# Ranking of tokens: the lane one-hot made in four parts, one index product moved to ScalarE, gather buffers cleared one stage earlier

**Profile.** One profiled execution on the slowest core, in us unless ns is written; L12 is line 12 of the kernel. 1 busy time (PEld: TensorE's weight loads), 2 busy tenths in 40 slices (PEclk: granted clock), 3 DMA queues, 4 the chain that ended last, 5 costly groups with the idle time before them and its releaser, 6 DMA issues. The chain is left out here.

```text
span 3821.6 us, 55074 instructions
## 1 busy us (share of the span) xinstructions
PE 3274.1 (86%) x19930; PEld 2164.5 (57%) x19930; DVE 2237.2 (59%) x5503; ACT 1342.5 (35%) x2390; POOL 975.4 (26%) x926
## 2 busy tenths in 40 slices
PE   5639996889999999999999999999998677739998
PEld 3428886544554554554554545545543455628887
DVE  6766665466556556566466466475464344366665
ACT  5503332133243243243243243342333333313333
POOL 4315553221111111111111112111110232214554
PEclk8669998889899898999899999999998878869999
DMA  8723332432432432432432523433321544313331
GB/s 284 239 26 100 108 104 95 132 117 86 108 117 86 112 113 86 135 90 86 135 90 86 142 83 104 124 93 93 103 86 43 187 154 138 110 20 96 105 104 47
DMA packets 195973, 417.33 MB, mean 109 GB/s; under 512 B 39750, under 2 KB 48966, under 8 KB 195680
## 3 DMA queue, kind: packets, MB, share of 16 engines
q1 hardware_dynamic: 166592, 346.36, 30.8%
q0 software_dynamic: 29120, 67.45, 5.6%
HBM read 267.79 MB, written 174.33 MB: 116 GB/s over the span
## 5 line engine op out<-in xcount | busy, mean ns | idle before, releaser
L1366 ACT ACTIVATE att_probs<-banks 128x1024 f32<-128x1024 f32 (+3 forms) x768 | 588.3, 811 | 994.0 <-PE banks L1627 991.8
L1473 DVE CUSTOM_DVE_ANT_0 banks<-banks,att_hide_k 128x128 f32<-128x128 f32 (+3 forms) x1024 | 496.2, 502 | 577.1 <-PE banks L1591 574.6
L1591 PE MATMUL banks<-att_ks,att_qs 96*128 96x512 f32 (+3 forms) x1536 | 575.3, 429 | 113.4 <-DMA att_ks<-rope_tmp 77.8
L1591 PEld LDWEIGHTS banks<-att_ks,att_qs 96*128 96x128 f32 x1536 | 296.2, 204 | 615.6 <-DVE att_mxp L1473 332.0
L1627 PE MATMUL banks<-att_qs,att_ks 97*128 97x512 f32 (+3 forms) x1536 | 450.9, 398 | 0.2 <-ACT att_probs L1366 0.2
L1476 DVE TENSOR_REDUCE att_mxp<-banks 128x1 f32<-128x512 f32 x512 | 352.1, 688 | 112.1 <-PE banks L1591 110.8
L1309 POOL TENSOR_TENSOR att_ra<-att_ra,att_roped_hi 128x512 fp32r<-128x512 f32 x128 | 160.6, 1275 | 959.8 <-ACT att_roped_hi L1351 959.8
L1647 PE MATMUL banks<-att_probs,att_v 128*32 128x512 f32 (+3 forms) x3072 | 360.8, 545 | 0.3 <-ACT att_acc L1374 0.3
L1647 PE MATMUL banks<-att_probs,att_ones 128*32 128x512 f32 (+3 forms) x3072 | 350.4, 531 | 0.0
L1627 PEld LDWEIGHTS banks<-att_qs,att_ks 97*128 97x128 f32 x1536 | 275.6, 209 | 28.5 <-ACT att_probs L1366 11.1
L1315 POOL TENSOR_TENSOR att_acc<-att_acc,att_den 128x512 f32<-128x512 f32 x64 | 82.2, 1284 | 727.3 <-DVE att_den L1492 727.3
(11 more groups left out here) (224 smaller groups left out, 5649.8 us busy)
## 6 DMA issues: line engine op xcount, KB each, us to landing
att_qs<-rope_tmp SPq DMA_DIRECT2D x96, 512.0 KB, 6.8
att_ks<-rope_tmp SPq DMA_DIRECT2D x96, 512.0 KB, 12.7
ffn_route_x<-x SPq DMA_DIRECT2D x32, 1024.0 KB, 6.7
x_rows<-ffn_route_x SPq DMA_DIRECT2D x32, 1024.0 KB, 6.6
att_wqk<-weight_parts SPq DMA_DIRECT2D x32, 1024.0 KB, 13.5
rope_tmp<-att_roped_hi SPq DMA_DIRECT2D x64, 512.0 KB, 3.0
rope_tmp<-att_ra SPq DMA_DIRECT2D x64, 512.0 KB, 3.0
att_xt<-x SPq DMA_DIRECT2D x16, 1024.0 KB, 16.2
```

What stands on the lines that cost most here:

```text
L1366: nc.scalar.activation(probs[:, t % 2, 2 * hp:2 * hp + 2, first:QB], s_bank[hp][:, :, first:QB], ACT.Exp, scale=SCALE).then_inc(exp_done, 1)
L1473: nc.vector.tensor_tensor_reduce(out=bank, in0=bank, in1=hide_k[:, QB - (k1 - k0):], scale=1.0, scalar=-BIG, op0=ALU.add, op1=ALU.max, acc ...
L1591: nc.tensor.matmul(w_bank[c % 2][:, 0:k1 - k0], qs[0:3 * HD, u.g % 2, h, i * P:(i + 1) * P], ks[0:3 * HD, u.g % 2, h, k0:k1], start=True, ...
```

**Old kernel.**

| what | before |
|---|---|
| median of 3 runs | 3833.35 us |
| time of the profiled execution | 3823.32 us |
| its span | 3821.6 us |
| busy PE / DVE / ACT / POOL | 86% / 59% / 35% / 26% |
| granted TensorE clock, 231.00 to 247.70 us | 0.50 |
| granted TensorE clock, 247.70 to 257.00 us | 0.72 |
| granted TensorE clock, 3421.00 to 3430.00 us | 0.83 |

**Computes.**

```python
def _L0_ffn_ref(hidden_states, router_w, Wa, Wb):
    N_EXPERTS, RANK, TOP_K = (8, 128, 2)
    x = hidden_states.reshape(-1, D)
    norm = jnp.maximum(jnp.linalg.norm(x, axis=-1, keepdims=True), 1e-12)
    router_logits = x / norm @ router_w
    routing_weights = jax.nn.softmax(router_logits.astype(jnp.float32), axis=-1)
    rw, selected_experts = jax.lax.top_k(routing_weights, TOP_K)
    rw = rw / jnp.sum(rw, axis=-1, keepdims=True)
    combine = jnp.sum(jax.nn.one_hot(selected_experts, N_EXPERTS) * rw[..., None], axis=1)
    out = jnp.zeros((x.shape[0], OUT_F))
    for e in range(N_EXPERTS):
        out = out + combine[:, e, None] * (x @ Wa[e] @ Wb[e])
    return out.reshape(B, S, OUT_F)
...
x = x + 0.5 * _L0_ffn_ref(_layernorm(x), L0_ffn_router_w, L0_ffn_Wa, L0_ffn_Wb)
x = x + _L0_attn_ref(_layernorm(x), L0_attn_w_q, L0_attn_w_k, L0_attn_w_v, L0_attn_w_o)
x = x + 0.5 * _L0_ffn_ref(_layernorm(x), L0_ffn_router_w, L0_ffn_Wa, L0_ffn_Wb)
```

**Patch.** The identity matrix and the gather buffers are allocated between the routing and the ranking stage and live through the expert stage. GpSimd clears the buffers in the ranking stage, behind its other constants, and the expert stage has neither the clearing nor an identity of its own. The product of the tile one-hot with the lane number goes from VectorE to ScalarE. The lane one-hot is made by four VectorE operations of 16 token columns each, and TensorE waits for each of the four in turn.

```diff
+    def keep_gathered(self, keep):
+        self.ident = keep("ident", [P, P], F32)
+        self.xg = keep("xg", [P, XG, ROW], F32)
...
 # rank_phase, gpsimd
                                     pattern=[[-1, P]], channel_multiplier=1).then_inc(ident_ready, 1)
+            nc.gpsimd.memset(s.xg[:], 0.0).then_inc(xg_zeroed, 1)
+            pool.wait_ge(xg_zeroed, 1)
 # rank_phase, scalar
             nc.scalar.activation(ratio[:], gap[:], ACT.Exp, bias=zero_col[:]).then_inc(ratio_ready, 1)
+            act.wait_ge(consts_ready, 4)
+            act.wait_ge(tile_ready, 1)
+            nc.scalar.activation(ids[:, :, 0], in_tile[:], ACT.Copy, scale=own1[:]).then_inc(lane_id_ready, 1)
 # rank_phase, vector
-            link(nc.vector.tensor_tensor(in_tile[:], part[:, 1].unsqueeze(2).to_broadcast([P, n, tiles]),
+            tile_made(nc.vector.tensor_tensor(in_tile[:], part[:, 1].unsqueeze(2).to_broadcast([P, n, tiles]),
                                          tile_no[:].unsqueeze(1).to_broadcast([P, n, tiles]), ALU.is_equal))
-            nc.vector.tensor_scalar(ids[:, :, 0], in_tile[:], own1[:], None, ALU.mult)
             nc.vector.tensor_tensor(ids[:, :, 1], in_tile[:], col_no[:].unsqueeze(2).to_broadcast([P, n, tiles]), ALU.mult)
-            nc.vector.tensor_tensor(in_lane[:], part[:, 0].unsqueeze(2).to_broadcast([P, n, P]),
-                                    lanes[:].unsqueeze(1).to_broadcast([P, n, P]), ALU.is_equal).then_inc(ids_ready, 1)
+            for c in range(CHUNKS):
+                own_cols = slice(c * n // CHUNKS, (c + 1) * n // CHUNKS)
+                nc.vector.tensor_tensor(in_lane[:, own_cols], part[:, 0, own_cols].unsqueeze(2).to_broadcast([P, n // CHUNKS, P]),
+                                        lanes[:].unsqueeze(1).to_broadcast([P, n // CHUNKS, P]),
+                                        ALU.is_equal).then_inc(ids_ready, 1)
 # rank_phase, tensor
-            pe.wait_ge(ids_ready, 1)
+            pe.wait_ge(lane_id_ready, 1)
             for j in range(n):
+                if j % (n // CHUNKS) == 0:
+                    pe.wait_ge(ids_ready, j // (n // CHUNKS) + 1)
                 mm = nc.tensor.matmul(id_bank[:, 0:2 * tiles], in_lane[:, j], ids[:, j].rearrange("p a t -> p (a t)"),
 # expert_phase, gpsimd
-            nc.gpsimd.memset(xg[:], 0.0).then_inc(xg_zeroed, 1)
-            nc.gpsimd.memset(ident[:], 0.0).then_inc(zeroed, 1)
-            pool.wait_ge(zeroed, 1)
-            nc.gpsimd.affine_select(out=ident[:], in_=ident[:], compare_op=ALU.not_equal, fill=1.0, base=0,
-                                    pattern=[[-1, P]], channel_multiplier=1).then_inc(ident_ready, 1)
-            pool.wait_ge(xg_zeroed, 1)
```

More of the change, by code:

```diff
@@ L33 @@
 WSTEP = 2 * D
+XG = 6
 def most_tiles(tokens):
@@ L534, in rank_phase @@
     n, tiles = s.n, s.tiles
-    PB = 4
+    PB, CHUNKS = 4, 4
     with ExitStack() as ctx:
@@ L543, in rank_phase @@
         zero_col = sb("zero_col", [P, 1], F32)
-        ident = sb("ident", [P, P], F32)
+        ident = s.ident
         first_w = sb("first_w", [P, n, NE], F32)
@@ L612, in rank_phase @@
         ident_ready = sem("ident_ready")
+        xg_zeroed = sem("xg_zeroed")
+        tile_ready = sem("tile_ready")
+        lane_id_ready = sem("lane_id_ready")
         expert_ready = sem("expert_ready")
@@ L678, in link, with tile_made @@
                 dve.wait_ge(step, taken[0])
+            def tile_made(ins):
+                ins.then_inc(tile_ready, 1)
+                dve.wait_ge(tile_ready, 1)
             def wide(col):
@@ L790, in expert_phase @@
     tiles = s.tiles
-    XG, RB, OFFS = 6, 3, 8
+    RB, OFFS = 3, 8
     with ExitStack() as ctx:
@@ L797, in sem @@
             return s.sem(f"{tag}_{name}")
-        ident = sb("ident", [P, P], F32)
-        xg = sb("xg", [P, XG, ROW], F32)
+        ident, xg = s.ident, s.xg
         xn = sb("xn", [P, 2, D], F32)
@@ L813, in expert_phase @@
         o_bank = [psum[:, 6], psum[:, 7]]
-        zeroed = sem("zeroed")
-        ident_ready = sem("ident_ready")
-        xg_zeroed = sem("xg_zeroed")
         xg_loaded = [sem(f"xg_loaded{i}") for i in range(XG)]
@@ L1011, in output @@
                 mm.then_inc(o_filled, 1)
-            pe.wait_ge(ident_ready, 1)
             last, offs = None, offsets(0)
@@ L1034, in feed_forward @@
         route_phase(nc, psum, f"{tag}_route", s, x_src, xs, a["router_w"], a["w_a"], a["w_b"], **more)
+        s.keep_gathered(keep)
         rank_phase(nc, psum, f"{tag}_rank", s, xs)
```

**Forecast.** The prediction took each ranking's serial chain as the bound: 1.66 + 5.5 - 0.15 + 3.2 = 10.2 us saved for one ranking, about 20.5 us for two. It forecast 3812.5 us, range 3802 to 3822 us.

**Effect.** Change in run time: -0.63%.

The changed kernel took 3806.26 us (median of 7 runs, 3791.75 to 3815.57), the kernel before 3826.74 us in its 7 runs (3817.67 to 3838.26). The ratio is 0.9937, with a 95% interval of 0.9914 to 0.9960, which is 15 to 33 us. The profiled execution has a span of 3804.5 us against 3821.6 us.

The account below looks back on a forecast made before the run.

Parts of the forecast that it names:

- The bound: End of each ranking and start of the expert stage: one serial chain without slack; what leaves it reaches the kernel's end.
- The product on ScalarE: Ranking: the lane-number product leaves VectorE, saving 1.66 us per ranking; ScalarE needs at most about 6.6 us, ready first.
- The overlap: End of ranking: TensorE's matmuls follow the comparison's quarters, saving 5.5 us per ranking, less 0.15 us for splitting.
- The start of the expert stage: Before the first gather: without clearing and identity about 0.6 us of issue remains, saving 3.2 us per ranking.
- The way to a slower kernel: Expert stage: new places of gather buffers and identity slow 182 tiles by 0.19 us each, near 3847 us; slower 2%.

**Why the prediction was right, and where its sizes were off.**

**The main cause.** The kernel became faster by about 21 us, because three pieces of serial work left the path from the start of the tile one-hot to the first normalisation of the expert stage, in each of two rankings. The largest is that the 64 matmuls overlap the lane comparison: undone alone, it made the path 6.37 and 5.83 us longer; done alone on the kernel before, it made it 6.26 and 4.98 us shorter. The clearing is 2.73 and 2.78 us, the product 1.62 and 1.68 us when undone alone (each read in one profiled execution). In the first ranking the three add up to 10.72 us, where 10.90 us were lost. In the second they add up to 10.29 us, where 9.71 us were lost, as the matmuls behind the undivided comparison took 7.38 us there and only 6.64 us in the kernel before. The making of the identity, some 0.3 us of a ranking, was not tested alone. The paths shrank from 39.92 and 38.56 us to 29.02 and 28.85 us, 20.6 us together; the measured ratios of 0.9937 (0.9914 to 0.9960) and, once more, 0.9940 (0.9918 to 0.9963) hold the 0.9946 that this gives.

**The bound.** It was said that each ranking is one chain without slack and that what leaves it reaches the end of the kernel. In the path this held: each of the undone pieces came back in full. At the end of the kernel it can be checked only to within the spread: in the two comparisons of the kernels, 24 executions of the one before and 19 of the changed one have means 22.8 us apart (95% interval some 17 to 29 us), where the paths give 20.6 us.

**The product on ScalarE** was counted at 1.66 us for a ranking, with at most 6.6 us on ScalarE. It gave 1.65 and 1.64 us and took 5.23 us on ScalarE, over before VectorE's remaining product was. The Trainium skill, page "ScalarE: Activation LUTs", section "What ACT_TABLE_LOAD costs", gives 186 ns + 0.833 ns for each element and about 93 ns for a pointer operand, which for 5824 elements is 5.13 us, an estimate; the trace agrees within 2%.

**The overlap** was counted at 5.5 us less 0.15 us for splitting, with about 1.5 us of matmuls left behind the last part. The tail was 1.55 and 1.51 us, so the mechanism was right. The tail of up to 3.3 us that was allowed for a low clock did not come, as the clock rose before the last part in both rankings. The splitting cost 0.21 us, from 8.68 to 8.89 us of comparison, a little more than said. The net was 6.05 us in the first ranking and 4.98 us in the second, on both sides of the 5.35 us forecast: before the change the train took 7.75 us in one and 6.64 us in the other. A single number for both was too coarse, but their mean of 5.5 us came close. The Trainium skill, page "Perfetto Trace Analysis", section "Optimizing Scalar/DVE Operations", says that breaking up instructions can let work complete sooner where ScalarE or VectorE isn't saturated but causes bubbles on other engines, and gives an overhead of some 60 ns for a VectorE operation on SBUF. The traces agree: VectorE is busy for 59% of the span, and each added operation cost 70 ns (0.21 us for three, and 0.28 us for four more in the kernel with eight parts).

**The start of the expert stage** was counted at 3.2 us, with 0.6 us of issue left. It gave 3.01 and 3.00 us. The mis-sized part is the issue: with the clearing back alone, 0.90 us lay between its end and the first gather, where 0.6 us was assumed. Of the 3.0 us nearly all is the clearing. That it costs nothing in the ranking was right: it ran there for 2.68 us from 200.8 us on, VectorE's operations took 0.69 us each just before and beside it, and from them to the tile one-hot it was 25.19 us, as in the kernel before.

**What was not forecast** are the 0.19 and 0.09 us less from the first gather to the first normalisation. They are of the size by which this piece also differs among kernels in which nothing there changed.

**The total** was forecast as 20.5 us off and came as 20.6 us on the paths, since an overlap taken about 0.15 us too small for a ranking and a start 0.2 us too large nearly cancel, and the 0.19 and 0.09 us came on top. That the total came so close is luck in part. The subtraction itself gives 3833.35 - 20.5 = 3812.85 us, not 3812.5 us. The forecast time of 3812.5 us is 6 us above the measured 3806.26 us, because the kernel before was counted at 3833.35 us from three runs and has 3826.74 us in seven.

**The way to a slower kernel**, by buffers in new places slowing the 182 tiles, did not come: 182 tiles at 0.19 us would have added 34.6 us outside the two paths, where the changed kernel took 3746.6 and 3750.3 us in two profiled executions and the kernel before 3743.1 us in one, all within the 3737.1 to 3753.0 us that the eight profiled executions show.

**What to carry to other kernels.**

Where one engine makes the whole of a tensor and the next then reads it slice by slice, make it in parts. As long as the consumer isn't behind when the last part is ready, the end moves to the last part of the producer plus the consumer's work on one part; here that saved 5 to 6 us, against 0.07 us for each added operation. Look at the first work of each stage that depends on nothing in the stage before (clearing, constants), and move it into the stage before, where its engine idles. Where the gain is below the spread of the whole kernel, measure it on a stretch between two events that both traces have.

**What the runs showed that was not expected.**

- With the overlap, the moment at which TensorE's clock rises no longer changed the time of the chain. The train of 64 matmuls starts at 1.2 GHz, behind about 25 us of idleness, and comes to 2.4 GHz on its way; it took 6.64, 7.38, 7.75 or 7.79 us when it ran behind the comparison. In four parts, the time from the start of the comparison to the last matmul was 10.40 to 10.44 us in both rankings of the changed kernel and of the kernel before with the parts alone. The windows of the changed kernel, first ranking (the clock is the first number behind the busy times), show that the clock was full in time for the last part:

```profile
240.30:242.50 2.20, 2.19 (x15) 2.18 (x16) 2.20 (x2) 0.00 (x0) 0.00 (x0) 0.50 0.02 7
242.50:244.70 2.20, 2.20 (x17) 2.18 (x16) 2.20 (x2) 0.00 (x0) 0.00 (x0) 0.50 0.00 0
244.70:247.00 2.30, 2.30 (x23) 2.28 (x21) 2.26 (x2) 0.00 (x0) 0.00 (x0) 0.69 0.00 0
247.00:248.40 1.40, 1.32 (x17) 1.09 (x14) 0.04 (x1) 0.00 (x0) 0.00 (x0) 1.00 0.00 0
```

  The counts in brackets include the matmuls that a window cuts. In the trace of this kernel a matmul starts every 0.152 us while the clock is 0.50 and every 0.078 us while it is 1.00, which is 2.43 or 1.25 us for 16 of them, and a part arrives every 2.20 us. At 1.2 GHz TensorE thus falls behind by 0.2 us with each part: it began the third one 0.55 us after it was ready. At 2.4 GHz it caught up: it began the last one 0.10 us after it was ready. In the ten rankings that were made in four parts (two in each of five profiled executions: the changed kernel twice, with the clearing put back, with the product put back, and the kernel before with the parts alone), the clock rose 5.6 to 8.3 us after the start of the comparison (read from the pace of the matmuls), before the last part was ready at 8.89 us, and they all took 10.40 to 10.44 us. Had it stayed at 1.2 GHz, the matmuls would have ended at 2.43 + 4 x 2.43 = 12.15 us, 3.3 us behind the comparison (an estimate; no run shows it). The Trainium skill, page "TensorE: Matmul & The Clock Gate", section "What's actually happening", says that the clock is released by activity and that the moment varies from run to run; the four lengths of the train agree.
- Parts of the kernel that no edit touched took between 3737.1 and 3753.0 us, at mean granted clocks of 0.897 and 0.891. This spread of 16 us is nearly as large as the whole gain: the kernel before with the parts alone had the same span (3804.3 us) as the fully changed kernel (3804.5 us), though its two paths were 9.4 us longer. What moves the clock from one execution to the next was not looked into.
- GpSimd started its first gather 1.3 us after the index table was written (249.64 to 250.97 us), although it had been idle for 47.5 us. With clearing in front, 0.5 us passed before the clearing and 0.90 us behind it, so the 2.68 us of clearing ahead of it hid none of it. Where the identity was made behind the clearing as well, as in the kernel before, it was 0.50 us ahead of them and 0.58 us behind. What GpSimd does in this time the trace does not show.
